# A recurrent layer with its products as three passes of split operands, and the context's quantisation one layer later

## The diff under test

Every weight but Wo, and x and u, get a high part (a copy by ScalarE into the reduced form) and a low part (the remainder, by a subtraction on VectorE or GpSimd). The left, right and gate products become three passes each; the first row's right product and the output product stay float32. ScalarE takes over the first tap of the convolution and computes a second exponential in the place of the reciprocal; GpSimd takes over the multiplication by `left`. The token-id layer's weights are loaded into the place of the recurrent layer's weights and split there, at its end. The context's maximum and rounding move into the token-id layer, on VectorE and GpSimd, a part per tile.

```diff
 # recurrent layer, ScalarE
+            def high_x(b):
+                act.wait_ge(x_in, b * 16)
+                nc.scalar.copy(x_hi, xT[:]).then_inc(x_hi_ready, 1)
+            def last_taps(row):
+                for m in range(KH):
...
+                    nc.scalar.activation(u[:, m, :], rin[:, m, 3:], ACT.Identity, bias=col(vec, "conv_b", m),
+                                         scale=col(vec, "w3", m)).then_inc(tap_ready, 1)
+            def high_u(b, m):
+                act.wait_ge(conv_done, b * KH + m + 1)
+                nc.scalar.copy(u_hi[:, m, :], u[:, m, :]).then_inc(u_hi_ready, 1)
+            def decays(b):
...
+                    nc.scalar.activation(beta[:, m, :], a[:, m, :], ACT.Exp, scale=minus_twice_rate[:, m:m + 1])
                     nc.scalar.activation(a[:, m, :], a[:, m, :], ACT.Tanh, scale=rate[:, m:m + 1]).then_inc(a_ready, 1)
...
+            nc.scalar.copy(flat(wl_hi), flat(wl[:])).then_inc(wl_hi_ready, 1)
+            act.wait_ge(wa_in, 16)
+            nc.scalar.copy(flat(wa_hi), flat(wa)).then_inc(wa_hi_ready, 1)
             right(0)
+            last_taps(0)
+            left_and_high_u(0)
...
+            for e in range(EXPERTS_B):
+                nc.scalar.copy(flat(w_b_hi[:, e]), flat(w_b[:, e])).then_inc(w_b_hi_ready, 1)
 # recurrent layer, GpSimd
+            def low_u(b):
+                for m in range(KH):
+                    pool.wait_ge(u_hi_ready, b * KH + m + 1)
+                    nc.gpsimd.tensor_tensor(u_lo[:, m, :], u[:, m, :], u_hi[:, m, :].bitcast(F32), ALU.subtract).then_inc(u_lo_ready, 1)
+            def times_left(b):
+                for m in range(KH):
+                    pool.wait_ge(scanned, b * KH + m + 1)
+                    nc.gpsimd.tensor_tensor(z_of[b][:, m, :], z_of[b][:, m, :], left[:, m, :], ALU.mult).then_inc(z_ready, 1)
+            nc.gpsimd.tensor_tensor(flat(wa_lo), flat(wa), flat(wa_hi).bitcast(F32), ALU.subtract).then_inc(wa_lo_ready, 1)
+            low_u(0)
...
 # recurrent layer, TensorE
-            def product(tile, w, m, moving, chunks):
+            def product(out, w_hi, w_lo, m, x_hi, x_lo, chunks):
+                now = slice(m * P, (m + 1) * P)
                 for k in range(chunks):
-                    last = nc.tensor.matmul(ps[:, tile % 8, :], w[:, k, m * P:(m + 1) * P], moving[:, k, :],
-                                            start=(k == 0), stop=(k == chunks - 1))
-                last.then_inc(tile_done, 1)
+                    nc.tensor.matmul(out, w_hi[:, k, now], x_hi[:, k, :], start=(k == 0), stop=False)
+                for k in range(chunks):
+                    nc.tensor.matmul(out, w_lo[:, k, now], x_hi[:, k, :], start=False, stop=False)
+                for k in range(chunks):
+                    last = nc.tensor.matmul(out, w_hi[:, k, now], x_lo[:, k, :], start=False, stop=(k == chunks - 1))
+                return last
...
+                    if m == 0:
+                        pe.wait_ge(u_lo_ready, b * KH + KH)
+                    product(ps[:, (A_at(b) + m) % 8, :], wa_hi, wa_lo, m, u_hi, u_lo, KH).then_inc(tile_done, 1)
 # recurrent layer, VectorE
-                    steps.after(nc.vector.tensor_scalar(beta[:, m, :], a[:, m, :], 1.0, None, ALU.add))
-                    steps.after(nc.vector.reciprocal(inverse[:, m, 0:S], beta[:, m, :]))
...
+                    steps.after(nc.vector.tensor_scalar(inverse[:], beta[:, m, :], 0.5, 0.5, ALU.mult, ALU.add))
+                    steps.after(nc.vector.tensor_tensor(beta[:, m, :], a[:, m, :], inverse[:], ALU.mult))
...
 # token-id layer, GpSimd (its first part; unshift_c subtracts `big` again, half by half)
+            def shift_c(b, half):
+                now = slice(half * KD * D // 2, (half + 1) * KD * D // 2)
+                pool.wait_ge(c_rounded, b + 1)
+                nc.gpsimd.tensor_tensor(c[:, b, now], c[:, b, now], big[b % 2][:, now], ALU.add).then_inc(c_shifted, 1)
...
 # token-id layer, VectorE: see_c in tiles 0 to 3, round_c from tile 5 on, a third of a batch per tile
+                b, part = part_of_c(n)
+                if n < B:
+                    see_c(n)
+                elif n >= FIRST_QUANT and b < B:
+                    round_c(b, part)
 # token-id layer: its own split of the weights goes
-            for e in range(E):
-                nc.scalar.copy(w_hi[:, e].rearrange("p k n -> p (k n)"), w[:, e].rearrange("p k n -> p (k n)")).then_inc(w_hi_ready, 1)
...
-            pe.wait_ge(w_lo_ready, E)
```

More of the change, by code:

```diff
@@ L117, in rglru_layer @@
+        u_hi = sb("u_hi", [P, KH, S], F32R)
+        xrow = sb("xrow", [P, KD, D])
+        u, left, a, gate_i, beta = (sb(n, [P, KH, S]) for n in ("u", "left", "a", "gate_i", "beta"))
+        inverse, zeros = sb("inverse", [P, S]), sb("zeros", [P, D])
+        bo = sb("bo", [P, D])
         vec = sb("vec", [P, len(VECTORS) * KH])
         half_b = sb("half_b", [P, KH])
-        z, s, s2, p, rate = (sb(n, [P, KH]) for n in ("z", "s", "s2", "p", "rate"))
-        bo = sb("bo", [P, D])
-        xT = sb("xT", [P, KD, S])
@@ L122, in rglru_layer @@
[L122 to L125, removed]
+        z, s, s2, p, rate, minus_twice_rate = (sb(n, [P, KH]) for n in ("z", "s", "s2", "p", "rate", "minus_twice_rate"))
         stats, mv, rstd = sb("stats", [P, 4, 6]), sb("mv", [P, 4, 2]), sb("rstd", [P, 4])
         power = sb("power", [P, 4])
-        w_b, who, row, tile_expert = route
@@ L129, in rglru_layer @@
-        c = [w_b[:, j].rearrange("p k n -> p (k n)") for j in (0, 1)]
-        big, cq = w_b[:, 2].rearrange("p k n -> p (k n)"), sb("cq", [P, KD * D], BF16)
-        c_amax, c_amax_all = sb("c_amax", [P, B + 1]), sb("c_amax_all", [P, 1])
+        w_b, w_b_hi, w_b_lo, who, row, tile_expert = route
         ps = ctx.enter_context(nc.psum_tensor("A_ps", [P, 8, 512], F32))
@@ L308, in _ @@
                                         myself[:, c:c + 1], None).then_inc(scattered, 16)
[L309 to L314, removed]
+            inverse_deviations(0)
+            times_left(1)
+            add_bias(1)
+            low_u(2)
+            inverse_deviations(1)
+            times_left(2)
+            add_bias(2)
+            low_u(3)
+            add_bias(3)
+            times_left(3)
+            pool.wait_ge(w_b_hi_ready, 1)
+            nc.gpsimd.tensor_tensor(flat(w_b_lo[:, 0]), flat(w_b[:, 0]), flat(w_b_hi[:, 0]).bitcast(F32), ALU.subtract).then_inc(w_b_lo_ready, 1)
+            inverse_deviations(2)
+            pool.wait_ge(w_b_hi_ready, 2)
+            nc.gpsimd.tensor_tensor(flat(w_b_lo[:, 1]), flat(w_b[:, 1]), flat(w_b_hi[:, 1]).bitcast(F32), ALU.subtract).then_inc(w_b_lo_ready, 1)
+            inverse_deviations(3)
+            pool.wait_ge(w_b_lo_ready, 2)
         @block.scalar
@@ L322, in _, with first_high_x @@
             nc.scalar.activation(z[:], z[:], ACT.Exp, scale=-1.0).then_inc(ready, 1)
-            act.wait_ge(ready, 2)
+            def first_high_x():
+                for k in range(KD):
+                    act.wait_ge(front_in[k], 32)
+                    nc.scalar.copy(x_hi[:, k, :], xT[:, k, :]).then_inc(x_hi_ready, 1)
+            def high_x(b):
+                act.wait_ge(x_in, b * 16)
+                nc.scalar.copy(x_hi, xT[:]).then_inc(x_hi_ready, 1)
             def right(row):
@@ L329, in right, with left_gate @@
                     act.wait_ge(r_done, row * KH + (m + 1))
-                    if m == 0:
-                        act.wait_ge(conv_done, row * KH)
                     nc.scalar.activation(rin[:, m, 3:], ps[:, (R_at(row) + m) % 8, :], ACT.Identity,
                                          bias=col(vec, "br", m)).then_inc(r_ready, 1)
-            def one_pass(b, more):
+            def last_taps(row):
                 for m in range(KH):
[L338 to L343, removed]
+                    act.wait_ge(r_ready, row * KH + (m + 1))
+                    if row:
+                        act.wait_ge(scanned, (row - 1) * KH + (m + 1))
+                    nc.scalar.activation(u[:, m, :], rin[:, m, 3:], ACT.Identity, bias=col(vec, "conv_b", m),
+                                         scale=col(vec, "w3", m)).then_inc(tap_ready, 1)
+            def left_gate(b, m):
+                act.wait_ge(tile_done, L_done(b, m))
+                nc.scalar.activation(left[:, m, :], ps[:, (L_at(b) + m) % 8, :], ACT.Gelu_apprx_tanh,
+                                     bias=col(vec, "bl", m)).then_inc(act_took, 1)
+            def high_u(b, m):
+                act.wait_ge(conv_done, b * KH + m + 1)
+                nc.scalar.copy(u_hi[:, m, :], u[:, m, :]).then_inc(u_hi_ready, 1)
+            def decays(b):
                 for m in range(KH):
@@ L347, in one_pass, with input_gates, roots @@
                                          bias=col(vec, "ba", m)).then_inc(act_took, 1)
+                if b == 0:
+                    act.wait_ge(ready, 2)
+                for m in range(KH):
                     act.wait_ge(act_took, A_took(b, m))
```

(179 more changed lines are left out.)

237 lines of the change are left out of this document (116 added, 121 removed).

## The program it belongs to

```
# layer 1: recurrent (4 x 512 tokens, D = 512, HID = 640)
left  = gelu(x @ Wl + bl)
u     = causal_conv4(x @ Wr + br, conv_w) + conv_b
r     = sigmoid(u @ Wa + ba);  i = sigmoid(u @ Wi + bi)
log_a = -8 * softplus(-lam) * r;  a = exp(log_a)
beta  = sqrt(max(1 - exp(2 * log_a), 1e-12))
h[t]  = a[t] * h[t-1] + beta[t] * i[t] * u[t]
x     = layernorm(x + ((h * left) @ Wo + bo))
# layer 2: token-id experts, one of four by the token's id; weights are the context
g     = x @ ctx[e].T;  x = layernorm(x + (silu(g) * g) @ ctx[e].T)
# layer 5 multiplies by the context rounded to fp8 (one scale from its largest magnitude)
scale = 448 / max(|ctx|);  q = round_fp8(clip(ctx * scale, -448, 448))
```

## The kernel as it stood

| quantity | before |
|---|---|
| median of three runs | 2509.42 us (2505.05 to 2516.38) |
| the profiled execution, its span | 2513.03 us, 2511.3 us |
| TensorE busy in the span | 2234.3 us (89%) |
| VectorE, ScalarE, GpSimd busy in the span | 1399.1, 675.1, 695.5 us |
| recurrent layer's matmuls | 6.1 to 386.7 us |
| token-id layer's first and last matmuls | 397.7 and 533.8 us |
| next layer's first matmul | 546.2 us |
| VectorE busy from 134 to 260 us | 120.0 of 126 us |
| TensorE's granted clock, 26 to 386 us | 1.00 |

### One profiled run, no edit

How to read it: one execution, slowest core, us unless ns; L and a number is a source line. 1 busy time by engine, 2 the same in 40 slices (tenths; PEclk the granted TensorE clock), 3 DMA queues, 4 the chain that set the end, 5 groups by cost and what they waited for, 6 DMA issues and landing times. The chain is left out here.

```text
span 2511.3 us, 29977 instructions
## 1 busy us (share of the span) xinstructions
PE 2234.3 (89%) x10237; PEld 1064.7 (42%) x10238; DVE 1399.1 (56%) x3204; ACT 675.1 (27%) x1186; POOL 695.5 (28%) x1018
## 2 busy tenths in 40 slices
PE   9999997976999999888999987478888888799993
PEld 4444445863444444344444443233333333334441
DVE  5999885644512223656676774855656564432224
ACT  2222223321012121224434433433322322002223
POOL 2210002415522321144333334011113131125553
PEclk9999998978999999999999998689999999999997
DMA  7322102243037776073443330310000000054444
GB/s 272 136 101 98 53 1 74 78 169 135 1 122 233 236 235 204 33 188 83 85 91 81 83 71 2 108 70 2 2 18 2 18 26 18 17 198 80 89 88 148
DMA packets 101701, 235.45 MB, mean 94 GB/s; under 512 B 18919, under 2 KB 42647, under 8 KB 94399
## 3 DMA queue, kind: packets, MB, share of 16 engines
q1 hardware_dynamic: 79006, 191.83, 24.2%
q0 software_dynamic: 22560, 41.87, 7.6%
HBM read 174.69 MB, written 63.53 MB: 95 GB/s over the span
## 5 line engine op out<-in xcount | busy, mean ns | idle before, releaser
L1913 DVE CUSTOM_DVE_ANT_0 D_ps<-D_ps,D_mask 128x256 f32<-128x256 f32 (+1 forms) x512 | 186.5, 418 | 69.4 <-PE D_ps L1810 68.2
L1662 POOL TENSOR_SCALAR_AFFINE_SELECT D_probs<-D_probs 128x256 f32<-128x256 f32 x256 | 106.1, 420 | 285.7 <-ACT D_probs L1720 285.5
L1720 ACT ACTIVATE D_probs<-D_ps 128x512 f32<-128x512 f32 (+1 forms) x256 | 125.3, 543 | 162.9 <-PE D_ps L1832 162.7
L2913 DVE TENSOR_REDUCE F_neg_max<-F_ps 128x4 f32<-128x2048 f32 (+1 forms) x64 | 93.9, 1488 | 107.8 <-PE F_ps L2811 101.6
L3355 PE MATMUL G_ps<-G_gate_up,G_xgT 128*128 x304 | 138.6, 599 | 0.3 <-DVE G_xgT L3446 0.3
L1223 PE MATMUL C_ps<-C_down_shared,C_hs 128*128 128x512 f32 x256 | 117.1, 606 | 20.9 <-DVE C_hs L1390 19.9
L2663 ACT ACTIVATE F_probs<-F_ps 128x1536 f32<-128x1536 f32 (+1 forms) x48 | 76.4, 1591 | 187.5 <-PE F_ps L2827 187.5
L1211 PE MATMUL C_ps<-C_xT,C_gate_shared 128*128 128x512 f32 x256 | 115.4, 593 | 0.6 <-ACT C_xT L1086 0.6
L1211 PE MATMUL C_ps<-C_xT,C_up_shared 128*128 128x512 f32 x256 | 115.1, 592 | 0.0
L1810 PE MATMUL D_ps<-D_k_stack,D_q_stack 96*128 96x256 bf16 (+1 forms) x512 | 92.8, 267 | 9.0 <-DVE D_maxima L1913 7.2
L1060 POOL DMA_INDIRECT expert_sums<-C_y,C_of_slot x32 | 50.2, 1570 | 173.3 <-ACT C_y L1127 117.1
(11 more groups left out here) (508 smaller groups left out, 4603.0 us busy)
## 6 DMA issues: line engine op xcount, KB each, us to landing
C_ring<-moe_experts_dram SPq DMA_DIRECT2D x32, 1536.0 KB, 7.2
qk_parts<-D_parts SPq DMA_DIRECT2D x32, 384.0 KB, 2.6
B_w<-ctx_dram SPq DMA_DIRECT2D x8, 1024.0 KB, 5.8
expert_sums<-A_cq SPq DMA_DIRECT2D x1, 8192.0 KB, 29.4
C_ring<-expert_sums SPq DMA_DIRECT2D x5, 1536.0 KB, 10.0
D_q_stack<-qk_parts SPq DMA_DIRECT2D x16, 384.0 KB, 4.8
D_k_stack<-qk_parts SPq DMA_DIRECT2D x16, 384.0 KB, 7.8
B_w<-ctxT_dram SPq DMA_DIRECT2D x1, 4096.0 KB, 15.5
```

Source lines behind the costliest of these rows:

```text
L1662: last = nc.gpsimd.affine_select(now[:, :, 0:P], now[:, :, 0:P], [[0, 2], [1, P]], ALU.is_ge, 0.0, base=0, channel_multiplier=-1)
L1720: nc.scalar.activation(probs[at % 2][:, 2 * pair:2 * pair + 2, 0:w], ps[:, 4 + unit % 3, :].rearrange("p (h q) -> p h q", h=2)[:, :, 0:w], ...
L1913: last = nc.vector.tensor_tensor_reduce(now, now, mask[:, first:256], 1.0, -3e38, ALU.add, ALU.max, maxima[n % 2][:, head, t:t + 1])
L2913: last = nc.vector.tensor_reduce(neg_max[n % 2][:, :, t], ps[:, 0:GROUP, at:at + w], AX_X, ALU.max, negate=True)
```

## Timing with the edit

Run time went up by 1.2%.

The changed kernel takes 2538.69 us (2533.82 to 2544.68, ten runs), beside 2507.93 us of the kernel before in the same rounds: ratio 1.0119, 95% interval 1.0105 to 1.0133. It is 1.2% slower, where 2,466 us was forecast.

What follows compares the result with a forecast made beforehand. The prediction took the recurrent layer to be bound by TensorE. Its terms, -54 (three passes) + 11 (waiting) - 6 (earlier split) + 6 (rounding) = -43 us from 2,509, gave 2,466 us, between 2,443 and 2,490.

Steps and rivals of the forecast that it cites:

- Three passes take 0.70 us where a float32 product takes 0.86, 54 us in all: Recurrent layer, TensorE: 340 left, gate and right products become three passes, 0.16 us less each, removing 54 us.
- Eleven us of waiting in the recurrent layer: Recurrent layer: subtractions ahead of the gates make some 8 us of waiting in the first row, 3 in the last.
- Splitting the token-id weights earlier takes off 5.7 us: Token-id layer: its weights, split inside the recurrent layer, spare TensorE the 5.7 us wait for VectorE's part.
- The rounding costs 6 us in the token-id layer: Token-id layer: GpSimd, 42.0 of 116 us busy, gets 48 us of quantisation; 6 us charged with the layer's end.
- The strongest way to a slower kernel: GpSimd and ScalarE late: some 12 us in each of four rows, 15 in token-id layer; about 2,518 us; slower 0.06.

## Looking back

### Why the prediction was wrong

The forecast was 43 us less; the measurement is 31 us more. **The main cause of the slower kernel is the context's rounding, moved into the token-id layer, where it costs 56 us**: without it, its loads and its maximum the changed kernel took 2482.7 us instead of 2538.7, and 1.0% less than the kernel before.

- *Three passes take 0.70 us where a float32 product takes 0.86, 54 us in all.* This held: 25 products took 17.36 us instead of 21.46, 0.694 us each.
- *Eleven us of waiting in the recurrent layer (8 in the first row, 3 in the last).* The total was too small, and the first row's near hit is in part luck. TensorE waited 4.6 + 4.0 us in the first row and 13.6 us in the last, 22.2 us. Only the 4.0 us lie where the forecast had them, ahead of the gates. The 4.6 us lie ahead of the left products: VectorE's last subtraction of x took 4.83 us instead of 0.68, beside GpSimd's subtraction for the gate weights wa. Of the 56 us that 0.164 us for each of 340 products makes, 26.6 were left at the layer's last product; the 7 to 9 us beyond the waits (the layer's first matmul came 1.4 us earlier) go with a granted clock of 0.95 from 26 to 134 us and 0.92 from 240 to 344 us, where it had been 1.00. In the last row only the left products stand between the right products and the gates, and the chain of scan, convolution, rounding and subtraction is longer; its fifteen convolution operations, with GpSimd at work beside them, took 20.4 us where 0.75 us each makes 11.3. Moving GpSimd's bias addition out of that chain took 3.5 us off both the convolution and the wait and left the total at 2539.6 us.
- *Splitting the token-id weights earlier takes off 5.7 us.* The wait for VectorE's split went, but the stretch from the recurrent layer's last product to the token-id layer's first became 7.5 us longer. VectorE's split of half those weights now lies ahead of the last layer norms, and four normalisations there took 6.09 us instead of 1.91, beside GpSimd's 4.5 us subtraction. VectorE's last one ended 12.6 us behind TensorE, where it had been 3.1. The context's loads also delay the gathers: from the first gather's issue to the first transpose it took 7.8 us with them and 3.5 us in the kernel without them.
- *The rounding costs 6 us in the token-id layer.* **This is the step that failed.** It set GpSimd's busy time (42 of 116 us, and 48 more) against TensorE's time and found that it fitted. GpSimd's operations were even shorter than charged (2.4 us for a half, not 3). But it charged nothing for what GpSimd's work does to VectorE beside it, nothing for the reduction, and nothing for what VectorE itself gets there, 29 us of maximum and rounding. From first to last product the layer took 168.7 us instead of 128.5, and its end 7.7 us longer, for three reasons.
  1. While GpSimd adds or subtracts, VectorE's normalisation stands: 2.26 us instead of 0.54, 32.8 us in 19 tiles. VectorE's part of the activation that comes next is late, and TensorE waits for it (8.2 us in sum, 1.5 before). With the additions and subtractions on VectorE the normalisation took 0.54 us and the kernel 18 us less, though VectorE had 18 us more to do; 7.5 us of that gain lie in the layer's end, which GpSimd's rounding no longer holds up. With GpSimd standing still as long, without data, the normalisation took 0.55 us and the kernel 15.5 us less. So what holds VectorE is GpSimd's data movement, not the length of its queue.
  2. The reduction over partitions holds GpSimd for some 13 us around a record of 0.38 us, and the powers and gathers behind it come late. Leaving it out took 14 us off. Leaving it out and giving the additions and subtractions to VectorE took 31.8 us off, the sum of both, so these are two costs. In the kernel before, the same reduction stood in the recurrent layer, where no gather waited behind it.
  3. The rest is some 24 us: with all elementwise work on VectorE and no reduction the kernel took 2506.9 us, with no rounding 2482.7. First to last product took 145.5 and 127.5 us there, and the first product came 4.9 us later with the rounding. That the 18 us are VectorE's own work (82.7 of 90 us busy) and the 4.9 mostly the loads is argued from the timelines; no run parts them. In the recurrent layer of the kernel before, the same work was hidden: from 26 to 386 us TensorE was busy throughout, VectorE for 326 of the 360 us.
- *The strongest way to a slower kernel: GpSimd and ScalarE late in all four rows, 15 us in the token-id layer, 2,518 us.* The middle rows were not late; the token-id layer cost three times as much. Its sum also leaves out the 6 us that the earlier split was to take off; with them it gives 2,512 us.

On the first of the three, the Trainium skill, page "SBUF — State Buffer", section "Who interferes with whom", says that a VectorE instruction in a two-port mode, or one with two SBUF inputs against a GpSimd instruction that reads SBUF, and the GpSimd instruction shut each other out for a whole instruction. This trace agrees: the normalisation, from SBUF to SBUF, took 2.26 us beside GpSimd's work and 0.54 us without it. Which port it is, no run here shows, and which of the two instructions goes first can't be read from these records.

Left open: how much of the lower clock comes from each wait, and what the rounding would cost if it went back into the changed kernel's shorter recurrent layer; no run put it there. The total of the kernel with the later bias addition didn't follow its 3.5 us: from the next layer's first matmul on, its profiled execution took 1970.0 us, that of the changed kernel 1963.3. Over all the kernels here that part, whose code is the same, took 1955.9 to 1970.0 us, so a single difference of a few us in the totals says little.

### What to carry to other kernels

Free time on GpSimd isn't free for VectorE: before giving GpSimd elementwise work on SBUF, ask which VectorE instructions run beside it, and price those from SBUF to SBUF as if they lasted until GpSimd is done, as the normalisation did here. A duration that grew while its shape stayed the same can be a wait that the profile lists as work. And work that costs nothing in one layer, because TensorE is the limit there, has to be priced anew where it goes: the same rounding was hidden in the recurrent layer and cost 56 us one layer later.

### What the runs showed of the hardware

- Two GpSimd operations back to back held one VectorE instruction through both: 5.77 us instead of 0.54. VectorE didn't get in between. By the records it had begun 0.78 us before the first of them.
- A reduction over partitions of one column had a record of 0.38 us, and GpSimd stood 6.1 us ahead of it; the power that followed came 6.2 us after its input was ready (433.5 us). With an elementwise operation in its place both gaps went, and the kernel took 13.6 us less.
- After its wait of 9.2 us TensorE ran at a granted clock of 0.50 (the 1.2 GHz level) from 445.2 to 450.2 us, and four matmuls took 2.06 us instead of 1.17; such a wait costs more than its length.
